# Feed-forward, attention and ternary layer in one block, with the residuals and norms begun inside the neighbouring stages

## The diff under test

The last three layers and the norms between and behind them become one block, `second_half`. The first four tiles' residual and norm behind the feed-forward are worked inside the 14 late steps of the down product, the other four beside the projections of attention's first half head. The moments are taken from PSUM, and the feed-forward's output is no longer copied out. The inverse root is a power on GpSimd, in place of a square root on ScalarE and a reciprocal. The ternary signs are made inside the feed-forward's first three iterations. Values are projected with fp32r parts, 512 wide, as the queries are, copied out and turned back by four transposes, where sixteen fp32 products of 128 x 128 made them before. The two last residuals and the ternary product go in pairs of tiles; the first pairs begin in attention's last seven steps. Each tile of the output is stored once its last add is done.

```diff
--- before.py
+++ after.py
-def ffn_block(k, ahead, parts, y):
...
+class Residual:
...
+    def add(self, dve, t, shifted):
+
+        dve.wait_ge(self.shifted_s, t + 1)
+        dve.tensor_tensor(self.x[:, t, :], self.x[:, t, :], shifted, ALU.add).then_inc(self.added_s, 1)
+
+    def sum_moments(self, dve, t):
+
+        dve.wait_ge(self.added_s, t + 1)
+        dve.bn_stats(self.st2[:, t, :], self.x[:, t, :]).then_inc(self.moments2_s, 1)
...
+    def root(self, pool, g):
+
+        ts = self.tiles(g)
+        gs = slice(ts[0], ts[-1] + 1)
+        pool.wait_ge(self.var_s, g + 1)
+        pool.tensor_tensor(self.rs[:, gs], self.var[:, gs], self.k.half[:, 0:self.group], ALU.pow).then_inc(self.root_s, 1)
...
+    def turn(self, pe, t, bank):
+
+        pe.wait_ge(self.normed_s, t + 1)
+        if t >= 2:
+            pe.wait_ge(self.low_s, t - 1)
+        for c in range(KD):
+            last = pe.transpose(bank[:, c * P:(c + 1) * P], self.xn[:, t % 2, c * P:(c + 1) * P], self.k.ident[:, :])
+        last.then_inc(self.turned_s, 1)
+def second_half(k, codes_scope, codes, lin, norms, parts, x, out, persistent):
...
+        weights(0)
+        largest_entries()
+        for n in range(MT):
+            if n + 1 < MT:
+                weights(n + 1)
+            hidden(n, 0)
+            if n == 0:
+                largest_row()
+            first_parts(n)
+            if n == MT - 2 * KD:
+                dve.wait_ge(ternary, 1)
+            hidden(n, 1)
+            if n == 0:
+                deltas()
+            if n == 1:
+                ternary_bounds()
+            if n == 2:
+                ternary_signs()
+        for m in range(MT):
+            low_hidden(MT + m, second[:, m, :])
+            if m == 1:
+                down_moments(0)
+                down_moments(1)
+            if m == 2:
+                down_moments(2)
+                down_moments(3)
+                n2.variance(dve, 0)
+            if m == 3:
+                n2.offset(dve, 0)
+            if 4 <= m < 8:
+                n2.add(dve, m - 4, z2[:, m % 2, :])
+                n2.sum_moments(dve, m - 4)
+            if m == 7:
+                n2.sum_variance(dve, 0)
+            if m == 8:
+                n2.sum_offset(dve, 0)
+            if 10 <= m:
+                n2.low(dve, m - 10, xh, xl, n2_bank(m - 10))
...
+        for i in range(MT - 1, B * MT):
+            down(i)
+            t = i - MT - 9
+            if 0 <= t < BT_:
+                if t == 0:
+                    pe.wait_ge(n2.shifted_s, BT_)
+                n2.turn(pe, t, n2_bank(t))
...
+    @block.sync
+    def _(sp):
+        sp.wait_ge(gu_mm, 4 * MT)
+        sp.wait_ge(h_s, 2 * MT)
+        sp.wait_ge(h_low, MT)
+        sp.wait_ge(w_low, MT)
+        for j in range(KVH):
+            if j:
+                sp.wait_ge(wq_low, (OWN + 1) * j)
+            sp.dma_start(wqkv[:, :, :, :], dr["w_qkv"][j]).then_inc(wqk_in, 16)
...
+        for t in range(NT):
+            sp.wait_ge(n4.added_s, t + 1)
+            sp.dma_start(rows(out, t), x[:, t, :]).then_inc(out_s, 16)
...
+            for c in range(KD):
+                last = product(pe, bank_of(u, h), (wh[:, h, c, :], wl[:, h, c, :]), (xh[:, c, bs], xl[:, c, bs]),
+                               c == 0, c == KD - 1)
+            last.then_inc(vt_mm if h == VT else proj, 1)
...
+        def turn_values(u):
+
+            pe.wait_ge(vt_moved, u + 1)
+            pe.wait_ge(sind, 2 * OWN * (u + 1))
+            for t in range(BT_):
+                last = pe.transpose(bank_of(u, VV)[:, t * P:(t + 1) * P], vT[:, t * P:(t + 1) * P], k.ident[:, :])
+            last.then_inc(v_turned, 1)
+
...
+        for n in range(ITEMS):
+            item(0, n)
+            if n in (3, 4):
+                for t in (2 * n - 2, 2 * n - 1):
+                    n2.turn(pe, t, n2_bank(t))
+        for s in range(-1, STEPS + 2):
+            if s + 1 < STEPS:
+                scores(s + 1)
+            u, items = ahead_items(s)
+            item(u, items[0])
+            if 0 <= s < STEPS:
+                turn(s)
+            if 0 <= s - 1 < STEPS:
+                weigh(s - 1)
+            if len(items) > 1:
+                item(u, items[1])
+            if s >= 2:
+                output(s - 2)
+            if s == TAIL + 2 or s == TAIL + 4:
+                for t in n3.tiles((s - TAIL - 2) // 2):
+                    n3.turn(pe, t, n3_bank(t))
+            if s == TAIL + 3 or s == TAIL + 5:
+                for t in n3.tiles((s - TAIL - 3) // 2):
+                    linear(t)
+        for g in (2, 3):
+            for t in n3.tiles(g):
+                n3.turn(pe, t, n3_bank(t))
+            for t in n3.tiles(g):
+                linear(t)
...
+        dve.wait_ge(table_in, 48)
+        for t in range(BT_, NT):
+            dve.wait_ge(y_mm, t + 1)
+            n2.moments(dve, t, down_out(t))
+        n2.variance(dve, 1)
+        rope(0, 0)
+        n2.offset(dve, 1)
+        rope(0, 1)
+        for t in range(BT_, NT):
+            n2.add(dve, t, z2[:, t % 2, :])
+            n2.sum_moments(dve, t)
+        n2.sum_variance(dve, 1)
+        rope(0, 2)
+        n2.sum_offset(dve, 1)
+        rope(0, 3)
+        n2.low(dve, BT_, xh, xl, n2_bank(BT_))
+        n2.low(dve, BT_ + 1, xh, xl, n2_bank(BT_ + 1))
+        rope(0, 4)
+        n2.low(dve, BT_ + 2, xh, xl, n2_bank(BT_ + 2))
+        n2.low(dve, BT_ + 3, xh, xl, n2_bank(BT_ + 3))
+        low_values(0)
+        for s in range(-1, STEPS + 3):
...
+            g = (s - TAIL) // 2
+            if s >= TAIL and s % 2 == TAIL % 2:
+                n3.variance(dve, g)
+                if g:
+                    n3.sum_offset(dve, g - 1)
+                    for t in n3.tiles(g - 1) if g < 3 else ():
+                        n3.low(dve, t, xh, xl, n3_bank(t))
+                if g == 2:
+                    for t in n3.tiles(0):
+                        spread_out(t)
+                    n4.variance(dve, 0)
+            if s > TAIL and s % 2 != TAIL % 2:
+                n3.offset(dve, g)
+                for t in n3.tiles(g):
+                    n3.add(dve, t, acc[:, t, :])
+                    n3.sum_moments(dve, t)
+                n3.sum_variance(dve, g)
+        n3.offset(dve, 3)
+        for t in n3.tiles(3):
+            n3.add(dve, t, acc[:, t, :])
+            n3.sum_moments(dve, t)
+        n3.sum_variance(dve, 3)
+        for t in n3.tiles(2):
+            n3.low(dve, t, xh, xl, n3_bank(t))
...
+            if m == 3:
+                n2.shift(act, 0, z2[:, 0, :], down_out(0))
+                n2.shift(act, 1, z2[:, 1, :], down_out(1))
+            if m in (4, 5):
+                act.wait_ge(n2.added_s, m - 3)
+                n2.shift(act, m - 2, z2[:, m % 2, :], down_out(m - 2))
+            if 6 <= m < 12:
+                own_high(0, m - 6)
+            if m == 8:
+                n2.norm(act, 0)
+                n2.norm(act, 1)
+            if 9 <= m < 13:
+                n2.high(act, m - 9, xh, n2_bank(m - 9))
+                if m < 11:
+                    n2.norm(act, m - 7)
...
-        y = k.keep("y", [P, NT, D])
...
-            ffn_block(k, codes, parts, y)
-            k.clear()
-        with ExitStack() as ctx:
-            parts, xT = turned_tensors(k, ctx, True)
-            head = HeadAhead(k, ctx)
-            norm_block(k, "n2", y, None, x, turned=xT, split=parts, ahead=head.load, clear=True)
-            attention_block(k, head, (xT, *parts), y)
-            k.clear()
-        with ExitStack() as ctx:
-            parts, xT = turned_tensors(k, ctx, True)
-            linear = TernaryAhead(k, ctx)
-            norm_block(k, "n3", y, None, x, turned=xT, split=parts, ahead=linear.load)
-            ternary_block(k, linear, parts, y)
-        norm_block(k, "n4", y, None, x, out=out)
+            second_half(k, codes_scope, codes, lin, norms, parts, x, out, ctx)
```

More of the change, by code:

```diff
@@ L1131, in ffn_block @@
         wgl = sb("wgl", [P, 2, 2 * D], F32R)
+        first = sb("h_first", [P, 2, S])
+        sgm = sb("sgm", [P, T])
+        tbn = sb("tbn", [P, D])
+        tmx = sb("tmx", [P, 2])
+        trow = sb("trow", [1, 1])
+        tones = sb("tones", [1, P])
+        tdl = sb("tdl", [P, 2, 2])
         wd = sb("wd", [P, MT, D])
-        first = sb("h_first", [P, 2, S])
         second = sb("h_second", [P, MT, S])
+        tw, twn = second[:, MT - 2 * KD:MT - KD, :], second[:, MT - KD:, :]
         hh = sb("hh", [P, 2, S], F32R)
@@ L1213, in _ @@
[L1213 to L1272, removed]
@@ new lines, in hidden, with low_hidden @@
+        def hidden(n, b):
+            dve.wait_ge(silu_s, 2 * n + b + 1)
+            dve.wait_ge(gu_mm, 4 * n + 2 * b + 2)
+            dst = second[:, n, :] if b else first[:, n % 2, :]
+            if b == 0 and n >= 2:
+                dve.wait_ge(h_low, n - 1)
+            dve.tensor_tensor(dst, gate_up(b, 1), sgm[:, b * S:(b + 1) * S], ALU.mult).then_inc(h_s, 1)
+        def low_hidden(i, src):
```

(353 more changed lines are left out.)

794 lines of the change are left out of this document (293 added, 501 removed).

## The computation

```python
x = x + _layernorm(_L0_attn_ref(_layernorm(x), ...))   # Mamba2, untouched
x = x + _layernorm(_L0_ffn_ref(_layernorm(x), ...))    # h = silu(x Wg) * (x Wu); h Wd, weights from NF4 codes
x = x + _layernorm(_L1_attn_ref(_layernorm(x), wq, wk, wv, wo))
x = x + _layernorm(_L1_ffn_ref(_layernorm(x), W, w_scale, b, b_scale))

# attention, 8 key heads with 4 query heads each, head size 128
q, k, v = rope(x @ wq), rope(x @ wk), x @ wv
scores = jnp.where((j <= i) & (j > i - 128), einsum(q, k) * 128 ** -0.5, neg)
out = einsum(softmax(scores), v) @ wo
# ternary layer
delta = 0.05 * jnp.max(jnp.abs(W))
Wt = jnp.where(W > delta, w_scale, jnp.where(W < -delta, -w_scale, 0))      # the same for the bias
return einsum(x, Wt) + bt
```

## The kernel as it stood

| | |
|---|---|
| median of 3 runs | 2855.37 us (2853.05 to 2857.54) |
| the profiled execution's own time | 2851.82 us |
| its span | 2850.1 us |
| PE (TensorE) busy | 2581.2 us (91%) |
| DVE (VectorE) busy | 2070.9 us (73%) |
| ACT (ScalarE) busy | 1660.9 us (58%) |
| POOL (GpSimd) busy | 1073.4 us (38%) |

### Its profile

One profiled execution on the slowest core, in us unless ns is written; L12 is line 12 of the kernel. 1 busy time (PEld: TensorE's weight loads), 2 busy tenths in 40 slices (PEclk: granted clock), 3 DMA queues, 4 the chain that ended last, 5 costly groups with the idle time before them and its releaser, 6 DMA issues. The chain is left out here.

```text
span 2850.1 us, 38420 instructions
## 1 busy us (share of the span) xinstructions
PE 2581.2 (91%) x13604; PEld 2070.8 (73%) x13604; DVE 2070.9 (73%) x3099; ACT 1660.9 (58%) x3291; POOL 1073.4 (38%) x702
## 2 busy tenths in 40 slices
PE   3699999999999999999999984799689999999983
PEld 1577877777777777777777763688478888888862
DVE  2187787777877877867877876444578888888866
ACT  3486676677667667756866753996433343443333
POOL 1265456546545644654654542001421011111002
PEclk7799999999999999999999997899899999999996
DMA  1443343344334334433433421441110101100001
GB/s 51 139 129 99 119 140 96 119 128 114 119 109 135 111 92 140 122 102 110 132 96 117 142 65 59 131 113 45 47 56 1 38 38 38 38 38 1 19 0 48
DMA packets 169725, 244.64 MB, mean 86 GB/s; under 512 B 47800, under 2 KB 115520, under 8 KB 159168
## 3 DMA queue, kind: packets, MB, share of 16 engines
q1 hardware_dynamic: 169536, 242.18, 27.9%
HBM read 236.89 MB, written 5.25 MB: 85 GB/s over the span
## 5 line engine op out<-in xcount | busy, mean ns | idle before, releaser
L856 POOL TENSOR_TENSOR in_wl<-ring,in_wh 128x512 fp32r<-128x512 f32 x288 | 424.7, 1476 | 640.5 <-ACT in_wh L752 639.9
L112 PE MATMUL mb<-xh,in_wh 128*128 128x512 f32 x1152 | 480.4, 417 | 34.9 <-POOL in_wl L856 33.4
L920 DVE SCALAR_TENSOR_TENSOR tmp<-mb,cw,tmp 128x511 f32<-128x511 f32 (+2 forms) x480 | 357.6, 748 | 182.7 <-ACT tmp L798 170.6
L114 PE MATMUL mb<-xh,in_wl 128*128 128x512 f32 x1152 | 457.9, 397 | 0.0
L113 PE MATMUL mb<-xl,in_wh 128*128 128x512 f32 x1152 | 456.1, 396 | 0.0
L762 ACT ACTIVATE mix<-mix,msmall 128x128 f32<-128x128 f32 x1024 | 307.2, 391 | 55.2 <-DMA mix<-decay_rows 55.2
L798 ACT ACTIVATE tmp<-mb,cw 128x512 f32<-128x512 f32 x160 | 124.8, 780 | 279.0 <-PE mb L114 279.0
L112 PEld LDWEIGHTS mb<-xh,in_wh 128*128 128x128 f32 x1152 | 217.9, 189 | 89.7 <-issue 47.0
L1663 ACT ACTIVATE sc<-sc,nb 128x256 f32<-128x256 f32 (+1 forms) x256 | 120.8, 473 | 244.5 <-DVE nb L1542 244.5
L114 PEld LDWEIGHTS mb<-xh,in_wl 128*128 128x128 f32 x1152 | 218.0, 189 | 53.2
L113 PEld LDWEIGHTS mb<-xl,in_wh 128*128 128x128 f32 x1152 | 218.5, 190 | 46.6 <-issue 3.6
(11 more groups left out here) (206 smaller groups left out, 6038.9 us busy)
## 6 DMA issues: line engine op xcount, KB each, us to landing
ring<-in_w_in SPq DMA_DIRECT2D x288, 256.0 KB, 4.2
mix<-decay_rows SPq DMA_DIRECT2D x64, 1024.0 KB, 5.2
tmp<-exp_rows SPq DMA_DIRECT2D x96, 256.0 KB, 4.0
wraw<-in_w_out SPq DMA_DIRECT2D x64, 256.0 KB, 4.7
q<-in_codes SPq DMA_DIRECT2D x14, 768.0 KB, 6.7
am<-in_scales SPq DMA_DIRECT2D x28, 384.0 KB, 5.0
wqkv<-in_w_qkv SPq DMA_DIRECT2D x8, 1280.0 KB, 6.1
wo<-in_w_o SPq DMA_DIRECT2D x8, 1024.0 KB, 4.8
```

Of the source, the lines that this page charges most:

```text
L112: pe.matmul(out, lh, rh, start=start, stop=False)
L114: return pe.matmul(out, ll, rh, start=False, stop=stop)
L856: pool.tensor_tensor(wl[:, it % 2, :], ring[:, it % RING, :], plain(wh[:, it % 2, :]), ALU.subtract).then_inc(w_low, 1)
L920: ins = dve.scalar_tensor_tensor(out=tmp[:, n % TMP, a:], in0=step_bank[n % 4][:, 0:512 - a], scalar=cw[:, n, TAPS - 1 - a:TAPS - a], in1= ...
```

## On the chip

Change in run time: -1.1%.

| | before | after |
|---|---|---|
| median | 2854.58 us (2853.05 to 2857.54, 4 runs) | 2823.73 us (2820.53 to 2827.43, 4 runs) |
| ratio | | 0.9891, 95% interval 0.9874 to 0.9908 |
| span of the profiled execution | 2850.1 us | 2821.3 us |
| PE / DVE / ACT / POOL busy | 2581.2 / 2070.9 / 1660.9 / 1073.4 us | 2577.5 / 2082.1 / 1669.5 / 1071.8 us |

What follows compares the result with a forecast made beforehand. Bound by TensorE in the down product and attention's steady steps, and by cross-engine chains at three seams. Sum: 2855 - 23 - 5 - 36 + 8 + 4 + 2 = 2805 us, range 2780 to 2829 us.

Steps and rivals of the forecast that it cites:

- the work put between the late down product's steps: Late down product: ScalarE and VectorE take some 12 us each between steps that follow in order, of which 4 us show.
- strongest way to the other side: Values' copies hold TensorE some 3 us per half head, late down product 10 us longer: about 2863 us; slower 0.03.
- the seams: Stretches between blocks, bound by chains across engines: gains of 23 us before first scores, 36 us behind attention's last moments.
- The last steps of attention: Last seven attention steps: some 18 us more VectorE work, of which 8 us were expected to show.
- The tail: Attention's last moments to the end: 68 us falls to about 32 us, gain 36 us.
- The signs: Ternary signs made in the feed-forward: 2 us given back.
- The seam: Down product's end to first scores, 53 us: VectorE paces it with some 30 us of work, gain 23 us.
- The values' new path: Values in attention: 3.7 us becomes about 3.4 us per half head, a gain of 5 us over sixteen.

## Afterwards

### Why the sum was 19 us too good

**The main cause.** The step that failed was the price of the work put between the late down product's steps. It was priced by load: ScalarE was busy for 15.7 and VectorE for 18.2 of 46 us there, so the 12 us that each was to get were to show as 4 us. The stretch grew by 24.6 us, from 43.3 to 67.9 us. Four waits of ScalarE, 23.1 us in all, made 19.6 us of it: ScalarE took a turned tile's high part in the very step behind whose down product TensorE made the turn, and the conversion of the next step's operands stood behind that in its queue. Down product, turn, high part, norm, conversion, low part and the next down product then ran one behind the other, 7 to 9 us a step in place of 2.85 us, and TensorE's clock was 0.92 of full speed on average. With the same operations, but the high and low parts of the turned tiles two steps later, the stretch took 48.3 us and the ratio to the kernel before went from 0.9891 to 0.9818, some 21 us; with the high parts alone one step later, and the two norms that go with them, it took 49.4 us. With the high and low parts of attention's first weights taken out from between the steps, 7.4 us of work for GpSimd, it stayed at 68.4 us. So the queue's order was the cause, and the load was not.

The prediction's strongest way to the other side did name this: in-order engines that lengthen the late down product, by 10 us more than the 4. That half came true with twice the size, 20.6 us more than the 4; it had been left out of the sum. That the time of 2823.7 us still lies between the 2780 and 2829 us forecast is owed to the width of that range, to the seams, which came out within 4 us, and to 3 us of luck in the unchanged code in front.

**What is left of that stretch.** With the high parts moved, the late down product is still 5 us longer than before the change. The 4 us of forecast were thus about right for the work without the mistake. By the trace TensorE stands there five times, 4.7 us in all, for the low parts of the down product's weights: three times (2.4 us) in steps in which ScalarE waits for VectorE's add before it scales the next tile, and the add waits for GpSimd (below), and twice (2.3 us) around the inverse root on GpSimd and the first two norms. The same five waits stand in the changed kernel and in the one whose first weights of attention were split behind the steps; no run took them away.

**The last steps of attention.** Forecast was 8 us of lengthening; it was 19.0 us. VectorE had a third of its time free in those steps, but the work, 15.7 us more of VectorE's busy time, was put where attention waits: between the low part of the probabilities and the low part of the weighted values, for which TensorE's next product stands. In the timelines of VectorE and then of TensorE in the changed kernel:

```profile
2745.31 0.15 DVE L1163 SCALAR_TENSOR_TENSOR n_off<-n_mv,n_rs 128x2 f32<-128x2 f32 x1
2746.35 0.69 DVE L1169 TENSOR_TENSOR x<-x,acc 128x512 f32<-128x512 f32 x1 [0.88 <-ACT acc L1220]
...
2749.34 0.17 DVE L1184 TENSOR_SCALAR n_var<-n_mv 128x2 f32<-128x2 f32 x1
2749.42 0.68 DVE L1860 TENSOR_TENSOR acc<-acc,bank 128x512 f32<-128x512 f32 x1
...
2750.74 0.67 DVE L1868 TENSOR_TENSOR ol<-bank,oh 128x512 fp32r<-128x512 f32 x1
```

```profile
2751.56 0.77 PE L112 MATMUL bank<-ph,vh 128*128 128x512 f32 x1 [4.96 <-DVE ol L1868]
```

Four microseconds of a pair's work, with a wait for ScalarE in it, stand ahead of attention's own add and low part, and TensorE is idle for 5.0 us until the low part is there. With all pairs begun behind attention this stretch took 33.5 us in place of 50.8 us. So the 8 us were mis-sized: the inserted work showed in full, 17 us for 16 us of it, where less than half was forecast to show.

**The tail.** Forecast was a gain of 36 us behind attention's last moments, and it was 39.6 us (68.3 to 28.7 us). Two parts of it can be told apart. With all pairs begun behind attention the tail took 53.2 us, 15 us less than before the change. In the kernel before, GpSimd's last low part ended at 2808.7 us and the first ternary product began 10.1 us later, behind an end of a block and the signs:

```profile
2807.40 1.26 POOL L176 TENSOR_TENSOR xl<-xT,xh 128x512 fp32r<-128x512 f32 x1 [0.76 <-ACT xh L248]
2818.74 0.79 PE L1803 MATMUL tb<-tsigns,xh 128*128 128x512 f32 x1 [5.41 <-DVE tsigns L1775]
```

The signs are now made in the feed-forward's first iterations, where they cost nothing that the traces show (211.6 us to the late down product before and after, where 2 us were forecast). That these 10 us are the larger part of the 15 is read from the trace; no run moved the signs alone, and the powers on GpSimd, the work in pairs and the earlier stores are in the 15 us too. The other 24 us are the pairs begun within attention, and they cost 17 us there. The overlap, which looks like the core of the change, was worth 7 us by the traces, about half of the 15 us that the tail gains without it.

**The seam and the values.** From the down product's end to the first scores the kernel took 53.2 us before and 29.6 us after, 23.6 us less for 23 us forecast. The forecast had VectorE fill the new stretch with some 30 us of rotations, moments and adds. VectorE was busy for 23.4 of the 29.6 us and waited for the rest, so the length came out by some luck: it was priced 6.6 us above the work in it, and the waits made that up. TensorE's wait for the normalised tiles fell from 20.8 to 7.0 us there. The values' new path was forecast at 5 us. From the first to the last scores the kernel took 6.2 us less. Eight steady steps took 85.5 us before and 84.7 us after, 5.0 us over six such rounds, and most of it sits in the steps that make the values, 10.35 to 10.01 us. The rest is 0.5 us lost in the first eight steps and 1.7 us gained in a single one near the end (8.6 to 6.9 us), whose cause stays open. Steady attention is bound by TensorE (296.7 of 300 us busy), and the other half of the feared way, that the values' copies on ScalarE would hold TensorE up by 3 us in each of sixteen half heads, did not come true.

### What to carry to other kernels

An in-order engine that fills a ring of operands should not take on, ahead of the next filling, a wait for what the ring's consumer makes in the same step: one step of distance between the consumer's output and the operation that reads it gave back 18.5 of 19.6 us here, with no operation added or left out. Free time on an engine prices only work whose inputs are ready when its turn comes; for each inserted operation ask which event it waits for, and what stands behind it in the same queue. Work put into a bound loop ahead of that loop's own critical operation was paid for at its full length here: the pairs, 16 us of VectorE's time, cost 17 us in attention's last steps to save 24 us behind them.

### What the runs showed of the hardware

GpSimd held VectorE up. In the late down product VectorE's add of two tensors in SBUF took 1.77 us in the changed kernel where it began just behind GpSimd's subtraction, and an add of the same shape 0.68 us where GpSimd was idle; a subtraction with one operand in PSUM took 0.68 us beside GpSimd's:

```profile
2002.40 1.27 POOL L1549 TENSOR_TENSOR wdl<-wd,wdh 128x512 fp32r<-128x512 f32 x1 [2.62 <-ACT wdh L2036]
2002.44 1.77 DVE L1169 TENSOR_TENSOR x<-x,n_shifted 128x512 f32<-128x512 f32 x1
...
2004.25 0.78 ACT L1220 ACTIVATE n_shifted<-bank,n_off,n_rs 128x512 f32<-128x512 f32 x1 [1.93 <-DVE x L1169]
...
2013.59 0.68 DVE L1169 TENSOR_TENSOR x<-x,n_shifted 128x512 f32<-128x512 f32 x1
...
2028.18 1.27 POOL L1549 TENSOR_TENSOR wdl<-wd,wdh 128x512 fp32r<-128x512 f32 x1 [4.80 <-ACT wdh L2036]
2028.22 0.68 DVE L1198 TENSOR_TENSOR xl<-bank,xh 128x512 fp32r<-128x512 f32 x1
```

The Trainium skill, SBUF — State Buffer, section SBUF: two separate sides, describes the port pair that VectorE and GpSimd share as an exclusive lock for the whole instruction, which a VectorE operation with two SBUF inputs contends for. The trace agrees: the add's extra 1.09 us are most of the 1.23 us that were left of GpSimd's operation, and the operation that reads PSUM was not held. ScalarE's next scaling then waited 1.93 us for the add, and the conversion of TensorE's next operands stood behind it.
